# Cross-attention with adaptive layer norm on one core: where ScalarE normalises, when GpSimd takes the roots, and which queue waits for the ring of K operands

## The chip, the cores and the metric

The kernel runs on one core of a Trainium2 chip, in one launch. The metric is the device time of that launch in microseconds (us). Engines are named as in the profile: PE is TensorE (PEld its weight loads), ACT is ScalarE, DVE is VectorE, POOL is GpSimd, SP is SyncE, whose queue issues every DMA here.

## The reference

There are 128 batches, each with 64 query rows, 64 context rows and a condition vector of 128. Query and context rows are layer-normalised, then scaled and biased by vectors made from the condition. Then comes attention with 16 heads of 8 columns, a projection and a residual:

```python
ss = silu(c) @ W_ss + b_ss                     # for x and for the context
h  = (x - mean) / sqrt(var + 1e-5)
xq, xkv = (1 + scale) * h + bias
q = xq @ Wq + bq ;  k, v = split(xkv @ Wkv + bkv)
out = softmax(q k^T / sqrt(8)) v               # per head
y = x + (out @ Wp + bp)
```

## The kernel before, in words

The batches are cut into 16 groups of 8. One group is 512 rows on the free axis (COLS) and is held as four tiles of 128 rows. A software pipeline runs over steps t = -3 to 17 (`steps`, L219). In a full step four groups are in work at once: group t+3 is normalised and transposed, group t+2 is projected to q, k and v and its operands are stacked, the row maxima of group t are taken, and groups t-1 and t-2 are attended (scores, exponentials, values), with the output of t-2 divided, projected and stored.

Every engine has its own program, written out by hand in the order in which it runs, and waits for the others by semaphores. `late` is true from t = 2; `prep` holds for t = -2 to 13; `norm` for t up to 12. So the steps in which all three hold are t = 2 to 12, eleven of them. A step has eight slots, one for each pair of heads; in a slot PE makes transposed scores T (`scores_k`, L830), ACT takes their exponential E (`exp`, L469), PE multiplies E by V into O (`values`, L844), and PE makes untransposed scores S (`scores_q`, L861) whose negated row maxima DVE takes (`maximum`, L675). Slots 0 to 2 finish group t-2 and slots 3 to 7 begin group t-1 (LAG is 3).

These parts of a step matter here:

- **Normalising.** DVE gathers statistics (L576, L587). POOL takes the roots in `root_links` (L351 to L362): var_eps, minus_mean, a power for rstd (L359), and shift. ACT then writes XN with scale rstd and bias shift, four tiles of C and four of X, eight instructions (`normalise`, L457). PE transposes C's at the end of the step and X's at the start of the next, both at L900, into bankC. DVE scales them into cT and xT (L647). PE makes k (L930), q (L940) and v (L969) of them.
- **Splitting q and k into bf16 parts.** DVE adds the bias (`biased`, L656). ACT copies the first part (`first`, L477). POOL subtracts it (`rest`, L389). ACT copies the second part (`middle`, L482). POOL subtracts that for the third (`last_part`, L398 for q, L405 twice for k).
- **Spreading k.** `spread` (L659) copies a part of k into kspread with two DVE copies of 64 partitions (L668): part 0 behind q's `biased`, part 1 behind the maximum of slot 3. Part 2 is written by POOL at L405. SP stacks kspread into KS (`k_stack`, L303) and q's parts into QS (`q_stack`, L311).
- **The K ring.** KS and QS are rings of four. The operand that group t+2 takes over is that of group t-2, whose last scores are those of slot 2 of the same step (semaphore `st_done[7]`). Before the change DVE waits for it at the head of `spread(0)`, in late steps.
- **Eviction of V.** After v's matmuls (L969) ACT copies bankA to VB in four instructions (`v_operand`, L489).
- **Output.** DVE divides O in two halves (`divide`, L683 and L687, into ON). Values of slot 4 wait for the first half; PE's transposes of ON (L1004) wait for the second. DVE writes OT (L776), PE projects it (L1031) into bankA, ACT copies YP (L560), and POOL adds the residual (L435) and prepares the next one (XB, L443).

The orders around the change are as follows, for a late step with `prep` and `norm`:

- POOL: rest(k), rest(q), root_links, last_part(k) (two instructions), last_part(q), nmax (L426, L428), Y, XB.
- ACT: exp 0, nmaxT, exp 1, first(k), exp 2, first(q), exp 3, middle(k), exp 4, middle(q), exp 5, V's eviction, exp 6, C's normalising, X's normalising, exp 7, YP.
- DVE: xT, mean and variance, maximum 0, biased k, maximum 1, biased q, spread 0, maximum 2, divide 0, maximum 3, spread 1, maximum 4, divide 1, maximum 5, OT, maximum 6, maximum 7, cT, statistics.
- SP: nmaxT's DMA, the output, loads of C and X, then k_stack and q_stack of parts 0, 1 and 2 in turn.
- PE: scores 0, scores 1, X's transposes, nmaxT, values 0, maxima 0, k, maxima 1, q, values 1, scores 2, maxima 2, values 2, scores 3, values 3, scores 4, maxima 3 and 4, values 4, scores 5, v, maxima 5, scores 6, values 5, ON's transposes, maxima 6, values 6, scores 7, values 7, maxima 7, C's transposes, projection.

Of the kernel before, what the change touches and what calls it, by code (L numbers as in the profile page):

```python
# [5 lines left out]
def cross_attention_kernel(  # L6
# [58 lines left out]
    HP = NH // 2  # L65
# [22 lines left out]
    with ctx:  # L88
# [3 lines left out]
        def sem(name):  # L92
            return ctx.enter_context(nc.semaphore(name))
# [113 lines left out]
        st_done = [sem(f"st_done{j}") for j in range(HP)]  # L207
# [11 lines left out]
        def steps(eng, step):  # L219

            for t in range(-3, GROUPS + 2):
                step(t, t % RING, load=0 <= t < GROUPS - 4, norm=t + 3 < GROUPS, prep=-2 <= t < GROUPS - 2,
                     maxima=0 <= t < GROUPS, early=1 <= t <= GROUPS, late=t >= 2)

        def since(t, n):

            return t >= n
# [29 lines left out]
        @block.sync  # L259
        def _(sp):  # L260
            sp.dma_start(cnd[:, :], cond).then_inc(cond_in, 16)
            sp.dma_start(C[:, 0], c_g[0]).then_inc(c_first[0], 16)
            sp.dma_start(X[:, 0], x_g[0]).then_inc(x_first[0], 16)
            sp.dma_start(wss[:, 0, :], Wss_q).then_inc(ss_in, 16)
            sp.dma_start(wss[:, 1, :], Wss_kv).then_inc(ss_in, 16)
            sp.dma_start(col_bss[:, 0:2], bss_q.rearrange("(a h) -> h a", a=2),
                         allow_slow_non_contiguous=True).then_inc(bias_in, 16)
            sp.dma_start(col_bss[:, 2:4], bss_kv.rearrange("(a h) -> h a", a=2),
                         allow_slow_non_contiguous=True).then_inc(bias_in, 16)
            sp.dma_start(wq[:, :], Wq).then_inc(w_in, 16)  # L270
            sp.dma_start(wkv[:, :], Wkv).then_inc(w_in, 16)
            sp.dma_start(C[:, 1], c_g[1]).then_inc(c_first[1], 16)
            sp.dma_start(X[:, 1], x_g[1]).then_inc(x_first[1], 16)
            sp.dma_start(col_b[:, 0:1], bq.rearrange("(hp r o) -> r hp o", r=R, o=1),
                         allow_slow_non_contiguous=True).then_inc(col_in, 16)
            sp.dma_start(col_b[:, 1:2], bkv[0:H].rearrange("(hp r o) -> r hp o", r=R, o=1),
                         allow_slow_non_contiguous=True).then_inc(col_in, 16)
            sp.dma_start(col_b[:, 2:3], bkv[H:2 * H].unsqueeze(1),
                         allow_slow_non_contiguous=True).then_inc(col_in, 16)
            for g in range(2, RING):  # L280
                sp.dma_start(C[:, g], c_g[g]).then_inc(c_first[g], 16)
                sp.dma_start(X[:, g], x_g[g]).then_inc(x_first[g], 16)
            sp.dma_start(wp[:, :], Wp).then_inc(wp_in, 16)
            sp.dma_start(bp_all[:, :], bp.partition_broadcast(P)).then_inc(bp_in, 16)
            sp.wait_ge(ones_ready, 1)
            for i in range(RING):
                sp.dma_start(KS[i][SROWS:AROWS, :, :, :],
                             head_ones[2 * HP:6 * HP, :, :, :]).then_inc(kones_in, 16)

            def step(t, ring, load, norm, prep, maxima, early, late):  # L290
                def load_inputs():

                    sp.wait_ge(bstat_ready[0], t + 4)
                    sp.dma_start(C[:, ring], c_g[t + 4]).then_inc(c_in, 16)
                    sp.dma_start(X[:, ring], x_g[t + 4]).then_inc(x_in, 16)

                def k_stack(part):

                    if prep:
                        sp.wait_ge((kspread_ready[0], kspread_ready[1], lo_ready[1])[part], t + 3)  # L300
                        for term in range(TERMS):
                            if K_TERMS[term] == part:
                                sp.dma_start(KS[(ring + 2) % RING][term:SROWS:TERMS, :, :, :],  # L303
                                             kspread[:, part, :, :, :]).then_inc(k_in[part], 16)

                def q_stack(part):
                    if prep:
                        sp.wait_ge((hi_ready, mid_ready, lo_ready)[part][0], t + 3)
                        for term in range(TERMS):
                            if Q_TERMS[term] == part:  # L310
                                sp.dma_start(QS[(ring + 2) % RING][term:SROWS:TERMS, :, :],  # L311
                                             parts[:, 0, part, :]).then_inc(q_in[part], 16)
                if early:

                    sp.wait_ge(mT_ready, t)
                    sp.dma_start(QS[(ring - 1) % RING][SROWS:AROWS, :, :], nmaxT[:, :]).then_inc(m_in, 16)

                if since(t, 3):
                    sp.wait_ge(y_ready, t - 2)
                    sp.dma_start(o_g[t - 3], Y[:, :, :]).then_inc(y_out, 16)  # L320
                if load:
                    load_inputs()
                k_stack(0)
                q_stack(0)
                k_stack(1)
                q_stack(1)
                k_stack(2)
                q_stack(2)

            steps(sp, step)  # L330
            for k in range(2):
                sp.wait_ge(y_part, k + 1)
                sp.dma_start(o_g[GROUPS - 1][:, 2 * k:2 * k + 2, :], Y[:, 2 * k:2 * k + 2, :]).then_inc(y_out, 16)
            sp.wait_ge(y_out, 16 * (GROUPS + 1))
            sp.wait_ge(kones_in, 16 * RING)

        @block.gpsimd
        def _(pool):
# [43 lines left out]
            def step(t, ring, load, norm, prep, maxima, early, late):  # L382
                def rest(i):

                    if prep:
                        if since(t, -1):
                            pool.wait_ge(lo_ready[i], t + 2)
                        pool.wait_ge(hi_ready[i], t + 3)
                        nc.gpsimd.tensor_tensor(qk_res[:, i, :], qk[:, i, :], parts[:, i, 0, :],  # L389
                                                ALU.subtract).then_inc(res_ready[i], 1)  # L390
# [17 lines left out]
                                pool.wait_ge((lo_upper, lo_ready[1])[h2], t + 3)  # L408


                rest(1)
                rest(0)
                if norm and maxima:
                    root_links(t + 3)
                last_part(1)
                last_part(0)
# [33 lines left out]
        def _(act):  # L450
# [20 lines left out]
            def step(t, ring, load, norm, prep, maxima, early, late):  # L471
# [23 lines left out]
                def exp_of_slot(slot):  # L495
                    g, j, behind = attended(t, slot)
                    if early if behind == 1 else late:
                        exp(g, j, since(t, behind + 1))

                def normalised_c():  # L500

                    act.wait_ge(root[-1], t + 4)
                    if prep:
                        act.wait_ge(cT_done, t + 3)
                    normalise(t + 3, (ring + 3) % RING, C, NP, 0, cn_ready)
                    normalise(t + 3, (ring + 3) % RING, C, NP, 1, cn_ready)

                def normalised_x():

                    if prep:  # L510
                        act.wait_ge(xT_done, t + 3)
                    normalise(t + 3, (ring + 3) % RING, X, 0, 0, xn_ready)
                    normalise(t + 3, (ring + 3) % RING, X, 0, 1, xn_ready)
# [25 lines left out]
                    middle(0)  # L539
                if t == -1:  # L540
                    normalised_x()
                exp_of_slot(5)
                if prep:
                    act.wait_ge(v_done, t + 3)
                    if not since(t, -1):
                        act.wait_ge(vb_ready, 2 * RING)
                    if late:
                        act.wait_ge(pv_done[HP - 1], t - 1)
                    v_operand(0)
                    v_operand(1)  # L550
                exp_of_slot(6)
                if norm and maxima:
                    normalised_c()
                    normalised_x()
                exp_of_slot(7)
                if late and t <= GROUPS:
                    act.wait_ge(yp_done, t - 1)
# [8 lines left out]
        def _(dve):  # L566
# [74 lines left out]
            def step(t, ring, load, norm, prep, maxima, early, late):  # L641
# [17 lines left out]
                def spread(part, ready, g):  # L659

                    dve.wait_ge(ready[1], g + 1)
                    if since(g, 1):
                        dve.wait_ge(k_in[part], 16 * K_TERMS.count(part) * g)
                    if part == 0 and late:
                        dve.wait_ge(st_done[HP - 1], t - 1)
                    for h2 in range(2):
                        p = slice(64 * h2, 64 * h2 + 64)
                        ins = nc.vector.tensor_copy(kspread[p, part, :, h2, :], by_batch(parts[p, 1, part, :]))  # L668
                    ins.then_inc(kspread_ready[part], 1)
# [393 lines left out]
```

## Time and profile before

| what | value |
|---|---|
| median of 3 runs | 306.08 us (305.59 to 310.84) |
| time of the profiled execution | 305.26 us |
| its span, first to last instruction | 303.5 us |
| granted TensorE clock, mean | 0.988 |
| busy: PE, DVE, ACT, POOL | 269.9 us (89%), 228.9 us (75%), 194.2 us (64%), 183.9 us (61%) |

The profiled execution's own time is 1.76 us above its span; that is what lies around the first and last instruction. Busy shares are averages over the whole span. The times of single instructions come from the timeline, in us from the start of the span.

### The profile page before, as it was taken

The page shows a single profiled execution, that of the slowest core. Times are in us where ns is not written, and L with a number is a line of the kernel's source. Part 1 is how long each engine was busy: PE and PEld are TensorE (multiplying, and loading weights), DVE is VectorE, ACT ScalarE, POOL GpSimd, SP SyncE. Part 2 cuts the span into 40 slices and gives each one's busy share as a digit, 9 for nine tenths or more (in the row PEclk, how much of TensorE's full clock was granted, in tenths as well). Part 3 has the DMA queues.
Part 4 walks back from the last instruction along what each step waited for, and adds up shares of the span by engine and source line. Part 5 has one row for each costly group of instructions (what it writes and reads, how often), then busy time and mean ns, then how long its engine had stood idle before and what let it go on. Part 6 is the DMA issues. An engine that isn't in the chain of part 4 may idle for free.

```text
span 303.5 us, 13840 instructions
## 1 busy us (share of the span) xinstructions
PE 269.9 (89%) x5771; PEld 205.6 (68%) x5771; DVE 228.9 (75%) x609; ACT 194.2 (64%) x417; POOL 183.9 (61%) x232
## 2 busy tenths in 40 slices
PE   5974599989898999999999999899999998999995
PEld 2631344476868686858686877768686867888673
DVE  7875597689788888888888979797978778657113
ACT  2463647295858586867777786958595865553540
POOL 7849659663848585858576776767676764320210
PEclk9999599999999999999999999999999999999999
DMA  6749989994979888888978797969693949410102
GB/s 170 203 50 201 224 234 240 220 213 118 230 192 211 188 218 213 191 211 198 202 216 194 207 201 196 223 185 235 161 250 86 237 112 239 112 31 14 41 4 69
DMA packets 57309, 52.66 MB, mean 174 GB/s; under 512 B 7072, under 2 KB 44832, under 8 KB 57248
## 3 DMA queue, kind: packets, MB, share of 16 engines
q1 hardware_dynamic: 57248, 51.79, 71.9%
q8 instruction: 45, 0.74, 1.1%
q14 instruction: 16, 0.13, 0.2%
HBM read 9.05 MB, written 4.19 MB: 44 GB/s over the span
## 4 chain that ended last, share of the span: by engine, by line
PE 47%; ACT 22%; DVE 15%; issue 7%; DMA 4%; SPq 2%; POOL 1%; DVEq 0%; ACTq 0%; POOLq 0%
ACT XN L457 12%; PE O L844 10%; PE T L830 7%; ACT VB L489 5%; PE bankC L930 5%; PE bankA L940 5%; PE bankA L969 5%; ACT E L469 4%; PE S L861 4%; DVE kspread L668 4%; DVE nmax L675 3%; PE bankC L900 3%; PE O L801 3%; DVE xT L647 3%; DMA KS<-kspread 2%
## 5 line engine op out<-in xcount | busy, mean ns | idle before, releaser
L469 ACT ACTIVATE E<-T 128x512 f32<-128x512 f32 x128 | 75.6, 593 | 39.5 <-PE T L830 31.6
L675 DVE TENSOR_REDUCE nmax<-S 128x8 f32<-128x512 f32 x128 | 87.2, 685 | 18.0 <-PE S L861 16.9
L844 PE MATMUL O<-VB,E 128*64 128x18 f32 x2048 | 80.8, 211 | 5.5 <-DVE ON L687 4.5
L844 PEld LDWEIGHTS O<-VB,E 128*64 128x64 f32 x2048 | 71.7, 138 | 19.3 <-issue 18.1
L389 POOL TENSOR_TENSOR qk_res<-qk,parts 128x512 f32<-128x512 f32 x32 | 37.2, 1163 | 43.9 <-ACT parts L477 43.9
L830 PE MATMUL T<-QS,KS 100*64 100x64 bf16 x2048 | 55.4, 197 | 1.6 <-ACT E L469 0.5
L861 PE MATMUL S<-KS,QS 96*64 96x128 bf16 x1024 | 50.9, 223 | 0.8 <-DVE nmax L675 0.7
L830 PEld LDWEIGHTS T<-QS,KS 100*64 100x64 bf16 x2048 | 44.3, 112 | 8.8 <-issue 3.9
L861 PEld LDWEIGHTS S<-KS,QS 96*64 96x64 bf16 x1024 | 34.3, 109 | 19.0 <-issue 16.2
L477 ACT ACTIVATE parts<-qk 128x512 bf16<-128x512 f32 x32 | 20.0, 626 | 34.2 <-DVE qk L656 34.2
L405 POOL TENSOR_TENSOR kspread<-qk_res,parts 64x512 bf16<-64x512 f32 x32 | 37.0, 1156 | 2.7 <-DMA KS<-kspread 1.0
L668 DVE COPY kspread<-parts 64x512 bf16<-64x512 bf16 x64 | 29.6, 462 | 8.6 <-DMA KS<-kspread 3.2
L435 POOL TENSOR_TENSOR Y<-YP,XB 128x512 f32<-128x512 f32 x15 | 19.1, 1271 | 28.1 <-ACT YP L560 28.1
L457 ACT ACTIVATE XN<-C,shift,rstd 128x128 f32<-128x128 f32 x64 | 26.2, 481 | 8.8 <-POOL shift L362 8.8
L489 ACT ACTIVATE VB<-bankA 64x256 f32<-64x256 f32 x64 | 25.5, 398 | 8.1 <-PE bankA L969 7.6
L900 PE MATMUL bankC<-ident,XN 128*128 128x128 f32 x112 | 18.7, 290 | 12.3 <-ACT XN L457 12.3
L801 PE MATMUL O<-ident_b 128*128 128x512 bf16 x83 | 25.2, 429 | 1.9 <-POOL ident_b L343 1.9
L359 POOL TENSOR_TENSOR rstd<-var_eps,minus_half 128x8 f32<-128x8 f32 x16 | 26.4, 1652 | 0.0
L457 ACT ACTIVATE XN<-X,shift,rstd 128x128 f32<-128x128 f32 x64 | 26.1, 480 | 0.0
L900 PEld LDWEIGHTS bankC<-ident,XN 128*128 128x128 f32 x112 | 12.3, 143 | 16.1 <-ACT XN L457 14.9
L426 POOL TENSOR_TENSOR nmax_b<-nmax,unit 128x64 bf16<-128x64 f32 x16 | 5.1, 320 | 27.5 <-DVE nmax L675 27.5
L482 ACT ACTIVATE parts<-qk_res 128x512 bf16<-128x512 f32 x32 | 20.1, 631 | 1.6 <-POOL qk_res L389 1.6
(91 smaller groups left out, 368.5 us busy)
## 6 DMA issues: line engine op xcount, KB each, us to landing
KS<-kspread SPq DMA_DIRECT2D x96, 256.0 KB, 5.1
QS<-parts SPq DMA_DIRECT2D x96, 128.0 KB, 4.3
C<-in_ctx_dram SPq DMA_DIRECT2D x16, 256.0 KB, 3.7
X<-in_x_dram SPq DMA_DIRECT2D x16, 256.0 KB, 4.2
out_dram<-Y SPq DMA_DIRECT2D x15, 256.0 KB, 3.0
QS<-nmaxT SPq DMA_DIRECT2D x16, 32.0 KB
KS<-head_ones SPq DMA_DIRECT2D x4, 64.0 KB
out_dram<-Y SPq DMA_DIRECT2D x2, 128.0 KB, 1.9
```

The source lines that it names most:

```text
L389: nc.gpsimd.tensor_tensor(qk_res[:, i, :], qk[:, i, :], parts[:, i, 0, :], ALU.subtract).then_inc(res_ready[i], 1)
L405: nc.gpsimd.tensor_tensor(kspread[p, 2, :, h2, :], by_batch(qk_res[p, 1, :]), by_batch(parts[p, 1, 1, :]), ALU.subtract).then_inc((lo_uppe ...
L457: ins = nc.scalar.activation(XN[:, n0 + n, :], inputs[:, ring, n, :], ACT.Identity, bias=shift[:, ring, n0 + n:n0 + n + 1], scale=rstd[:, ...
L469: nc.scalar.activation(E[:, j % 2, :], T_ps[j % 2][:, :], ACT.Exp, scale=SCALE).then_inc(exp_done[j], 1)
L489: ins = nc.scalar.activation(v_dst[64 * h2:64 * h2 + 64, :, b, :, h2 * HC:h2 * HC + DH], v_src[64 * b:64 * b + 64, :, :, h2, :], ACT.Copy)
L668: ins = nc.vector.tensor_copy(kspread[p, part, :, h2, :], by_batch(parts[p, 1, part, :]))
L675: nc.vector.tensor_reduce(nmax[:, :, j, :].rearrange("p h n -> p n h"), S_ps[j % 2][:, :].rearrange("p (n h k) -> p n h k", n=NP, h=2), AX ...
L801: nc.tensor.matmul(bank[:, :], ident_b[:, :], ident_b[:, :].unsqueeze(1).to_broadcast([P, 4, P]), start=True, stop=True)
L830: ins = nc.tensor.matmul(T_ps[j % 2][64 * h2:64 * h2 + 64, b * L:(b + 1) * L], KS[ring][0:AROWS, j, b, h2 * L:(h2 + 1) * L], QS[ring][0:AR ...
L844: ins = nc.tensor.matmul(O_ps[half][64 * b:64 * b + 64, at:at + VC], E[:, j % 2, (2 * n + b) * L:(2 * n + b + 1) * L], VB[ring][:, 2 * n + ...
L861: ins = nc.tensor.matmul(S_ps[j % 2][64 * b:64 * b + 64, n * 2 * L:(n + 1) * 2 * L], QS[ring][0:SROWS, j, c:c + L], KS[ring][0:SROWS, j, 2 ...
L900: ins = nc.tensor.transpose(bank[:, n * P:(n + 1) * P], XN[:, n0 + n, :], ident[:, :])
```

## The change

It touches four places, all in late steps only. SP waits for `st_done[7]` ahead of the stacking, and DVE no longer does. POOL runs root_links ahead of rest(k) and rest(q). ACT normalises C ahead of exp 5 and V's eviction, and X between exp 6 and exp 7. Steps up to t = 1 keep their order, and so does ACT in steps without `norm`.

```diff
@@ SP
                 if load:
                     load_inputs()
+                if prep and late:
+                    sp.wait_ge(st_done[HP - 1], t - 1)
                 k_stack(0)
                 q_stack(0)
@@ POOL
+                if norm and late:
+                    root_links(t + 3)
                 rest(1)
                 rest(0)
-                if norm and maxima:
+                if norm and maxima and not late:
                     root_links(t + 3)
                 last_part(1)
                 last_part(0)
@@ ACT
-                exp_of_slot(5)
-                if prep:
+                def values_copied():
+
                     act.wait_ge(v_done, t + 3)
                     if not since(t, -1):
                         act.wait_ge(vb_ready, 2 * RING)
                     if late:
                         act.wait_ge(pv_done[HP - 1], t - 1)
                     v_operand(0)
                     v_operand(1)
-                exp_of_slot(6)
-                if norm and maxima:
-                    normalised_c()
-                    normalised_x()
+
+                if prep and late:
+                    if norm:
+                        normalised_c()
+                    exp_of_slot(5)
+                    values_copied()
+                    exp_of_slot(6)
+                    if norm:
+                        normalised_x()
+                else:
+                    exp_of_slot(5)
+                    if prep:
+                        values_copied()
+                    exp_of_slot(6)
+                    if norm and maxima:
+                        normalised_c()
+                        normalised_x()
                 exp_of_slot(7)
@@ DVE
                     if since(g, 1):
                         dve.wait_ge(k_in[part], 16 * K_TERMS.count(part) * g)
-                    if part == 0 and late:
-                        dve.wait_ge(st_done[HP - 1], t - 1)
                     for h2 in range(2):
```

## Rows read from the trace of the kernel before

**Rows 1.** Chain that ended last, 146 to 180 us: by line, and one piece (start, us, what).
```profile
by line: ACT XN L457 19.8%; ACT VB L489 8.7%; ACT E L469 7.8%; issue 7.7%; PE O L844 7.2%; PE T L830 7.1%; PE bankA L969 6.5%; PE bankC L930 6.4%; PE bankA L940 6.2%; PE bankC L900 4.6%; DVE xT L647 4.1%; DVE nmax L675 4.1%; DVE kspread L66
...
152.83 0.28 PE T L830 x16
```

**Rows 2.** Timeline of PE, one step (start, us, engine, line, operation, count, idle before).
```profile
147.13 0.98 PE L830 MATMUL T<-QS,KS 100*64 100x64 bf16 x32
147.67 0.33 PEld L830 LDWEIGHTS T<-QS,KS 100*64 100x64 bf16 x16 [0.21 <-ACT E L469]
148.05 0.66 PE L900 MATMUL bankC<-ident,XN 128*128 128x128 f32 x4
...
152.67 0.42 PE L830 MATMUL T<-QS,KS 100*64 100x64 bf16 x16
...
160.09 0.63 PE L844 MATMUL O<-VB,E 128*64 128x18 f32 x16
...
161.45 0.66 PE L900 MATMUL bankC<-ident,XN 128*128 128x128 f32 x4 [0.48 <-ACT XN L457]
...
162.93 0.98 PE L830 MATMUL T<-QS,KS 100*64 100x64 bf16 x32
```

**Rows 3.** Timeline of ACT, the same step, from the exponential of slot 2.
```profile
153.13 0.60 ACT L469 ACTIVATE E<-T 128x512 f32<-128x512 f32 x1 [0.90 <-PE T L830]
...
155.62 0.64 ACT L482 ACTIVATE parts<-qk_res 128x512 bf16<-128x512 f32 x1
156.52 0.60 ACT L469 ACTIVATE E<-T 128x512 f32<-128x512 f32 x1 [0.27 <-PE T L830]
157.61 1.63 ACT L489 ACTIVATE VB<-bankA 64x256 f32<-64x256 f32 x4 [0.49 <-PE bankA L969]
159.27 0.60 ACT L469 ACTIVATE E<-T 128x512 f32<-128x512 f32 x1
...
162.84 0.58 ACT L469 ACTIVATE E<-T 128x512 f32<-128x512 f32 x1
163.31 0.58 ACT L560 ACTIVATE YP<-bankA 128x512 f32<-128x512 f32 x1
```

**Rows 4.** Timeline of POOL and DVE, the same step: roots, rest(k), and both spreads.
```profile
149.53 1.26 POOL L443 TENSOR_TENSOR XB<-X,bp_all 128x512 f32<-128x512 f32 x1
...
152.38 1.16 POOL L389 TENSOR_TENSOR qk_res<-qk,parts 128x512 f32<-128x512 f32 x1 [1.58 <-ACT parts L477]
...
153.23 0.75 DVE L668 COPY kspread<-parts 64x512 bf16<-64x512 bf16 x2 [0.25 <-PE T L830]
...
155.50 0.20 POOL L355 TENSOR_TENSOR var_eps<-meanvar,eps_all 128x8 f32<-128x8 f32 x1
...
155.83 1.64 POOL L359 TENSOR_TENSOR rstd<-var_eps,minus_half 128x8 f32<-128x8 f32 x1
155.94 0.58 DVE L668 COPY kspread<-parts 64x512 bf16<-64x512 bf16 x2
```

**Rows 5.** Timeline of step 13, which has no roots and no normalising.
```profile
242.25 0.98 PE L830 MATMUL T<-QS,KS 100*64 100x64 bf16 x32
...
247.62 0.42 PE L830 MATMUL T<-QS,KS 100*64 100x64 bf16 x16
...
250.46 2.38 POOL L405 TENSOR_TENSOR kspread<-qk_res,parts 64x512 bf16<-64x512 f32 x2
...
250.89 2.09 DVE L668 COPY kspread<-parts 64x512 bf16<-64x512 bf16 x2
...
254.53 0.63 PE L1004 MATMUL bankC<-ident,ON 128*128 128x128 f32 x4 [0.95 <-issue]
...
256.03 0.63 PE L844 MATMUL O<-VB,E 128*64 128x18 f32 x16
```

**Rows 6.** Timeline of step -2: a spread that begins just ahead of rest(k).
```profile
18.65 1.45 DVE L668 COPY kspread<-parts 64x512 bf16<-64x512 bf16 x2 [1.28 <-ACT parts L477]
18.76 1.19 POOL L389 TENSOR_TENSOR qk_res<-qk,parts 128x512 f32<-128x512 f32 x1 [2.34 <-ACT parts L477]
```

## Prediction

> **What bounds the kernel now.** I read the chain of waits first, then the timeline of one full step engine by engine, then the odd steps at either end. PE is busiest, but the chain of a full step runs through ACT: its largest share is the normalising [rows 1]. The full step repeats every 15.80 us (162.93 less 147.13 [rows 2]), and eleven of them (t = 2 to 12) are changed. In such a step PE waits in two places for the ACT block between the exponentials of slots 6 and 7. It sits idle 0.48 us ahead of C's transposes at 161.45, and scores of slot 1, at 147.67, wait for the exponential of slot 7, which stands behind eight normalising instructions. Scores that wait for nothing let the next instruction follow 0.28 us on (the piece of the chain at 152.83 [rows 1]). From scores 0 to X's transposes PE now takes 0.92 us (148.05 less 147.13 [rows 2]), where two such and the 0.07 us of lag before an fp32 matmul would be 0.63. So the second wait is worth 0.29. Together PE could win 0.48 + 0.29 = 0.77 us in a step.
>
> **ACT.** Nothing is added or removed; eight instructions move. From the exponential of slot 6 to that of slot 7 are 3.57 us (162.84 less 159.27 [rows 3]), of which the exponential has 0.49, so four tiles take 1.54. Behind the copy of q's middle part ACT now idles 0.27 + 0.49 = 0.76 us, waiting for scores 5 and for v [rows 3]. C's 1.54 us goes there. Counted from middle(q), which starts at 155.62 and takes 0.64: C's tiles can start at 156.15 (0.53 on, as neighbours overlap by about 0.1), exp 5 at 156.15 + 1.54 = 157.69, the eviction 0.49 on at 158.18, and exp 6 1.66 on (159.27 less 157.61 [rows 3]) at 159.84, where it is at 159.27 now: 0.57 later. The trace has no such order, so I bound this: 0.57 - 0.1 if the lags shrink, 1.54 if no idle time were left to fill. Exp 6 ends at 160.44, and values of slot 7, at 160.09 now, would start near 160.49: 0.40 us later. In exchange slot 7's exponential comes at 161.87 in place of 162.84, ahead of what PE then needs, and both waits above are gone. ACT alone would give this step: scores 2 to exp 2 is 0.46 (153.13 less 152.67), exp 2 to exp 6 is 159.84 - 153.13 = 6.71, its own 0.60 and 0.05 of lag, values 7 to scores 0 of the next step is 162.93 - 160.09 - 0.48 = 2.36 (I take 2.31, as maxima 7 to the transposes then runs without a gap), and scores 0 to scores 2 is 152.67 - 147.13 - 0.29 = 5.25. The sum is 15.38, 0.42 less than now.
>
> **DVE and SP.** The wait for the K ring costs DVE 0.25 us ahead of spread 0 [rows 4], and goes. SP takes the same wait; it had to wait for the copy behind it anyway, so the DMAs of part 0 start no later for it. Behind SP's wait stand all six stackings, which need parts that come later still; the loads, the output and nmaxT's DMA stand ahead of it. This is worth at most 0.25 on values of slot 4, which wait for the first division, and nothing where ACT or the next point sets the step. I take nothing.
>
> **POOL.** The same four small instructions move. They take from 155.50 to the first L405, 2.27 us, the power 1.64 of it [rows 4]. POOL is free from 150.79, when XB ends, to 152.38, 1.58 us by that row. The roots want 2.27, so rest(k) would start at 153.06 in this step. YP's copy no longer stands behind slot 7's exponential: it started at 163.31 and could at about 163.05, when its matmuls end, so Y, XB and the roots are 0.26 earlier. Against scores 2, which come 0.29 earlier, rest(k) starts at +0.37 us after the change and -0.29 before. Its reader, middle(k) on ACT, has slack (it ends at 153.54 by its row, and ACT, which starts exp 2 at 153.13, has that, first(q) and exp 3 to do at about 0.5 each before it comes to middle(k) at 154.6), so this delay is hidden, with 0.4 us to spare. rest(q) waits for first(q) as before.
>
> What then stands beside what is the point. DVE's copies for a spread are short when POOL is idle or in the power: two take 0.58 us at 155.94, inside the power of 155.83 to 157.47 [rows 4]. Beside a large POOL instruction they are not: a copy ends only when POOL's instruction has, and the second meets POOL's next. In step 13 there are no roots, so last_part(k) follows rest(q) at once, at 250.46, and spread 1 at 250.89 takes 2.09 us in place of 0.58 [rows 5]. PE then idles 0.95 us ahead of ON's transposes at 254.53, because maximum 4 and the second division are late, where in a full step it does not wait there. **With the roots moved to the front, every full step becomes like step 13**: rest(q) is followed at once by last_part(k), and spread 1 falls into it. That is the price of this edit, eleven times.
>
> The Trainium skill, "SBUF — State Buffer", on the shared port pair, says that VectorE in a two-port mode and GpSimd lock the pair against each other, that whoever starts first holds it for its whole instruction, and that the other fully blocks. Step 13 agrees (2.09 us); the power does not, for the copies inside it are short (0.58 us). By that page the roots' present place would cost spread 1 about 1.1 us of the power's 1.64, which would leave the swap nearly free and the step at ACT's 15.38; the measured 0.58 decides, and the sum goes by it.
>
> Spread 0: its first copy can start at 152.98, +0.31 us after scores 2 (+0.23 if DVE's overlap of neighbours is counted), and rest(k) now starts at +0.37. That is the picture of step -2, where a copy starts 0.11 ahead of rest(k), the first passes, the second is held, and the two take 1.45 us [rows 6], so they would end at +1.7, against 153.98, +1.31, now. Values 4 come about 0.4 later. It stays hidden if POOL sets the end of spread 1, as below. The cost of this collision is between 0 (the copies pass) and one more POOL instruction (1.16 us).
>
> **The sum.** In step 13 scores 2 to ON's transposes is 254.53 - 247.62 = 6.91 us, and from there to values 7 it is 1.50 [rows 5]. This length is set by first(q), rest(q), last_part(k), the held copies, maximum 4 and the division, none of which the change shortens, and a later spread 0 does not lengthen it as long as spread 1 starts before last_part(k)'s first instruction ends. With scores 0 to scores 2 at 5.25 and values 7 to scores 0 at 2.31 the step is 5.25 + 6.91 + 1.50 + 2.31 = 15.97 us. Values 7 are at 13.66 from the step's start and slot 6's exponential ends at 13.02 (5.25 + 0.46 + 6.71 + 0.60), so ACT is not what decides. Counted the other way: 15.80 - 0.48 - 0.29 + 0.95 = 15.98. So it is 0.17 to 0.18 us more in a step, and 11 x 0.18 = 2.0 us in all. Step 13 gains the 0.29 that step 2 lacks, which is in the count of eleven. Against the profiled execution's 305.26 us this is 307.3. The median of the runs shown is 0.8 higher, so I predict 308.0 for the median. A measurement of this kernel tells about 2% (6.1 us) from no change, so this is a forecast of no difference.
>
> **Rivals.**
> (a) ACT sets the step: 15.38, 11 x 0.42 = 4.6 us less, 301.5. It needs the held spread 1 to stay off the path. For it: DVE has idle time behind maximum 5. Against it: the 0.95 us in step 13, in just this arrangement. Chance 0.12.
> (b) Neither port nor ACT decides, and PE runs without its waits: 15.80 - 0.77 = 15.03, 8.5 us less, and with the 0.25 of the K ring up to 11: 297.6 to 295. For it: PE is 89% busy and would just keep its pace. Against it: (a)'s ACT chain too would have to be shorter than its rows. Chance 0.07.
> (c) rest(k) gets ahead of spread 0. The margin is only 0.06 to 0.14 us. Both copies are then held, the second starts at about +1.67 (0.37 + 1.16 + 0.14 of lag) and takes 0.29, and rest(q), due at +1.72 (in step 13 last_part(k) starts at 250.46, +2.84, and rest(q) 1.12 ahead of it), starts 0.25 later; so does everything that hangs on it: 16.2, 4.6 us more, 310.7. Chance 0.15.
> (d) Slower: in that same place rest(q) wins against the second copy. Spread 0 ends one instruction later (1.16 us), spread 1, at +3.27 now (155.94) and +3.65 by my count, starts at +4.9, after the first half of last_part(k) is over (+2.84 and half of 2.38, +4.0). It is then held by the second half and by last_part(q), one instruction further than in step 13. 15.97 + 1.2 = 17.2, 11 x 1.4 = 15 us more, 321. It decides once spread 1 starts more than 0.36 us later than I have it. For it: POOL would have no gap between large instructions. Against it: rest(q) waits for first(q), so there is a gap. Chance 0.18.
> The change does do what it says: C's normalising needs roots that are done 3 us before it.
>
> **How the numbers follow.** My forecast has 0.48. The range must hold the unknown of each term (0 to 1.16 at spread 0, 0.2 of lags) and leave out at most 2 in 10, so it goes from below (a) to above (c), 300.5 to 314.0, and leaves out (b) and most of (d). Faster by over 2% is (b): 0.07. Slower is (d): 0.18. The rest is 0.75.
>
> **What would show it.** Right: a full step of about 16.0 us; no idle time ahead of C's transposes; scores 1 without a wait on the exponential; spread 1 at about 2 us beside L405 in steps 2 to 12, with POOL's root series ending ahead of rest(k); idle time of near 1 us ahead of L1004 in each; spread 0 near 1.4 us. Wrong: spread 1 at 0.6 us; values 7 waiting for the exponential of slot 6 (then (a)); a full step near 17 us with L398 beside spread 1 (then (d)); spread 0 with both copies held (then (c)).

## The result and the profile after

The changed kernel takes 308.23 us (median of 8 runs), the kernel before 307.4 us in its 8 runs. The ratio is 1.0054 with a 95% interval of 1.003 to 1.0078: slower by half a per cent, which is about 1.7 us and inside the 2% that counts as no difference. A few executions of each kernel had a lower granted clock and took longer, so the ratio leaves them out and is not that of the two medians. The forecast was 308.0. The profiled execution took 308.34 us over a span of 306.6, against 305.26 over 303.5.

A full step, from projection to projection, is 15.98 us after and 15.80 before. These are the two windows: start and end, length, then busy us and count of instructions of PE, PEld, DVE, ACT and POOL, and at the end the granted clock, the DMA share and GB/s. Kernel after:

```profile
147.77:163.75 15.98, 14.68 (x355) 11.83 (x354) 14.87 (x38) 11.81 (x27) 11.05 (x13) 1.00 0.86 203
```

The same stretch of the kernel before:

```profile
146.15:161.95 15.80, 14.70 (x356) 11.88 (x355) 13.29 (x37) 11.94 (x27) 11.02 (x14) 1.00 0.86 209
```

PE, ACT and POOL are as busy as before and the clock is full in both. Only DVE, the third pair of numbers, has 1.58 us more, with the same work to do. The groups of the profile say in which line. Of the kernel after (before: 29.6 us, mean 462 ns, for the same 64 copies):

```profile
L683 DVE COPY kspread<-parts 64x512 bf16<-64x512 bf16 x64 | 50.8, 794 | 5.2 <-DMA KS<-kspread 2.4 <-ACT parts L481 1.7 <-ACT parts L486 0.6
```

The timeline of the kernel after, one full step, with the instructions that answer to [rows 2 to 4]:

```profile
148.75 0.69 PE L845 MATMUL T<-QS,KS 100*64 100x64 bf16 x32
149.38 0.66 PE L915 MATMUL bankC<-ident,XN 128*128 128x128 f32 x4
...
154.02 0.42 PE L845 MATMUL T<-QS,KS 100*64 100x64 bf16 x16
154.22 0.20 POOL L364 TENSOR_TENSOR shift<-minus_mean,rstd 128x8 f32<-128x8 f32 x1
...
154.25 1.50 DVE L683 COPY kspread<-parts 64x512 bf16<-64x512 bf16 x2
...
154.38 1.21 POOL L391 TENSOR_TENSOR qk_res<-qk,parts 128x512 f32<-128x512 f32 x1
...
156.86 2.39 POOL L407 TENSOR_TENSOR kspread<-qk_res,parts 64x512 bf16<-64x512 f32 x2
...
157.34 0.65 PE L859 MATMUL O<-VB,E 128*64 128x18 f32 x16 [0.39 <-DVE ON L702]
157.50 1.64 ACT L461 ACTIVATE XN<-C,shift,rstd 128x128 f32<-128x128 f32 x4
157.71 1.69 DVE L683 COPY kspread<-parts 64x512 bf16<-64x512 bf16 x2
...
160.95 0.63 PE L1019 MATMUL bankC<-ident,ON 128*128 128x128 f32 x4 [0.55 <-issue]
161.17 0.60 ACT L473 ACTIVATE E<-T 128x512 f32<-128x512 f32 x1
...
162.45 0.63 PE L859 MATMUL O<-VB,E 128*64 128x18 f32 x16
...
163.26 0.66 PE L915 MATMUL bankC<-ident,XN 128*128 128x128 f32 x4
```

Read it as follows. Both waits for ACT are gone: C's transposes at 163.26 have no idle time, and from scores 0 to X's transposes PE takes 0.63 us (149.38 less 148.75) where it took 0.92. In their place PE stands 0.55 us idle ahead of ON's transposes at 160.95. Spread 1, at 157.71, lies inside the two L407 of POOL (L405 before) and takes 1.69 us in place of 0.58. Spread 0, at 154.25, starts 0.13 us ahead of rest(k); its first copy passes, the second is held (1.16 us long), and the two take 1.50 us in place of 0.75. Values of slot 4, at 157.34, come 3.32 us after the scores of slot 2 (154.02), where before it was 2.90 us (scores 2 at 152.67 [rows 2]):

```profile
155.57 0.65 PE L844 MATMUL O<-VB,E 128*64 128x18 f32 x16 [0.37 <-DVE ON L687]
```

The span grew by 3.1 us, which splits by the projections of each step: 0.3 lies ahead of the first changed step, 0.44 in step 2, 2.00 in steps 3 to 12 (0.17 to 0.20 each, one of them 0.30), minus 0.28 in step 13, and 0.61 in step 14, whose cause is open. The kernel of experiment five has this step at 12.07 us in one execution and at 11.48 in another, and the kernels here at 12.08 and 11.47, so it need not belong to the change. Steps 2 to 13 therefore carry 2.2 us; the rest is in steps whose order is unchanged, and the timed runs show 1.7.

### The profile page after: what moved, and what is told of

Same layout as the page of the kernel before. It is cut to its first block, busy times and chain, and to the rows that moved or that the text cites. A ratio compares the mean times of both kernels' runs of the same rounds, so it can differ in the third digit from the quotient of the medians.

```text
span 306.6 us, 13852 instructions
## 1 busy us (share of the span) xinstructions
PE 272.0 (89%) x5771; PEld 206.7 (67%) x5771; DVE 246.1 (80%) x609; ACT 193.0 (63%) x417; POOL 184.5 (60%) x232
## 4 chain that ended last, share of the span: by engine, by line
PE 54%; DVE 21%; issue 13%; DMA 5%; SPq 3%; ACT 3%; POOL 1%; DVEq 0%; POOLq 0%; ACTq 0%
PE O L859 13%; PE S L876 8%; PE T L845 6%; DVE bstat L593 6%; PE bankC L945 5%; PE bankA L955 5%; PE bankA L984 5%; DVE kspread L683 4%; DMA KS<-kspread 3%; DVE nmax L690 3%; PE bankC L1019 3%; PE O L816 3%; DVE xT L664 2%; PE bankA L1046 2%; DVE cT L664 2%
## 5 line engine op out<-in xcount | busy, mean ns | idle before, releaser
L876 PE MATMUL S<-KS,QS 96*64 96x128 bf16 x1024 | 53.2, 223 | 2.6 <-DVE nmax L690 2.2
L683 DVE COPY kspread<-parts 64x512 bf16<-64x512 bf16 x64 | 50.8, 794 | 5.2 <-DMA KS<-kspread 2.4
L845 PE MATMUL T<-QS,KS 100*64 100x64 bf16 x2048 | 53.3, 197 | 0.5 <-ACT E L473 0.5
L845 PEld LDWEIGHTS T<-QS,KS 100*64 100x64 bf16 x2048 | 43.4, 112 | 6.5 <-issue 3.5
L407 POOL TENSOR_TENSOR kspread<-qk_res,parts 64x512 bf16<-64x512 f32 x32 | 37.0, 1157 | 3.4 <-DMA KS<-kspread 1.7
L984 PE MATMUL bankA<-wkv,cT 128*128 128x128 f32 x128 | 19.3, 296 | 1.9 <-DVE qk L673 1.9
```

The source lines that it names most:

```text
L407: nc.gpsimd.tensor_tensor(kspread[p, 2, :, h2, :], by_batch(qk_res[p, 1, :]), by_batch(parts[p, 1, 1, :]), ALU.subtract).then_inc((lo_uppe ...
L845: ins = nc.tensor.matmul(T_ps[j % 2][64 * h2:64 * h2 + 64, b * L:(b + 1) * L], KS[ring][0:AROWS, j, b, h2 * L:(h2 + 1) * L], QS[ring][0:AR ...
L876: ins = nc.tensor.matmul(S_ps[j % 2][64 * b:64 * b + 64, n * 2 * L:(n + 1) * 2 * L], QS[ring][0:SROWS, j, c:c + L], KS[ring][0:SROWS, j, 2 ...
L984: ins = nc.tensor.matmul(A_ps[:, n * H:(n + 1) * H], cT[:, t % 2, n * P:(n + 1) * P], wkv[:, H:2 * H], start=True, stop=True)
```

## The experiments

All times of a step below are read from the projections of neighbouring full steps in the middle of the span. Ratios are to the kernel before. Scores 2 and values 4 are PE's scores of slot 2 and its values of slot 4, and a time with a plus sign is counted from the start of scores 2.

**One: the roots alone.**

```diff
+                if norm and late:
+                    root_links(t + 3)
                 rest(1)
                 rest(0)
-                if norm and maxima:
+                if norm and maxima and not late:
                     root_links(t + 3)
```

> The kernel before with one edit: in late steps the roots stand ahead of rest(k) on GpSimd; ScalarE's order and the wait for the K ring stay as they were. Theory (the held spread): the copies of spread 1 meet L405 and take about 2 us in place of 0.58, PE idles about 0.95 us ahead of ON's transposes, and ScalarE's block between slots 6 and 7, which is not delayed by this, is then ready when PE comes, so its 0.48 and 0.29 us of waits vanish by themselves. The step is 15.80 + 0.95 - 0.48 - 0.29 = 15.98 us, the same as with the whole change, 2 us over the kernel before. Rival (ScalarE's new order is what costs and the roots are free): 15.80 us and no difference.

Measured: ratio 1.024 (1.0196 to 1.0284), a step of 16.45 us. Both expectations missed; the edit costs 0.65 us a step, not 0.18. The timeline of this kernel:

```profile
188.49 0.42 PE L832 MATMUL T<-QS,KS 100*64 100x64 bf16 x16
...
188.85 1.16 POOL L389 TENSOR_TENSOR qk_res<-qk,parts 128x512 f32<-128x512 f32 x1
189.05 1.41 DVE L670 COPY kspread<-parts 64x512 bf16<-64x512 bf16 x2 [0.25 <-PE T L832]
190.21 1.26 POOL L389 TENSOR_TENSOR qk_res<-qk,parts 128x512 f32<-128x512 f32 x1 [0.20 <-ACT parts L479]
...
192.05 0.65 PE L846 MATMUL O<-VB,E 128*64 128x18 f32 x16 [0.39 <-DVE ON L689]
192.42 1.56 DVE L670 COPY kspread<-parts 64x512 bf16<-64x512 bf16 x2
```

With the ring's wait still on DVE, spread 0 begins 0.20 us behind rest(k). Its first copy is held, 1.10 us long, and the second, a short one of 0.29, follows only then and runs into rest(q), which takes 1.26 us in place of 1.16. Values 4 fall to +3.56 us (192.05 less 188.49; +2.90 before), and in ACT's old order that lateness runs through scores 5, v, V's eviction and exp 6, with the whole normalising block behind it, into the step: the chain of waits of this run goes by spread 0, values 4, v, V's eviction, exp 6, the normalising and exp 7. So it is spread 0 that costs here, and spread 1 hides behind ACT.

**Two: the K ring's wait alone.**

```diff
+                if prep and late:
+                    sp.wait_ge(st_done[HP - 1], t - 1)
                 k_stack(0)
...
-                    if part == 0 and late:
-                        dve.wait_ge(st_done[HP - 1], t - 1)
```

> The kernel before with one edit: SP's queue waits for the K ring and VectorE does not. Theory (the held copy): in the kernel before the first copy of spread 0 ends 0.14 us after rest(k) on GpSimd ends, whenever it began, so starting it 0.25 us earlier brings nothing: spread 0 grows from 0.76 to about 1.0 us, values of slot 4 start where they did, and the step stays 15.80 us. Rival (the wait was on the path and is gained): 0.25 us in a step, 15.55, 3 us in all.

Measured: ratio 1.001 (0.9982 to 1.0039), a step of 15.80 us. In the timeline spread 0 starts earlier and takes 1.09 us in place of 0.75, while values 4 keep their place:

```profile
184.52 1.17 POOL L391 TENSOR_TENSOR qk_res<-qk,parts 128x512 f32<-128x512 f32 x1 [1.57 <-ACT parts L479]
185.04 1.09 DVE L668 COPY kspread<-parts 64x512 bf16<-64x512 bf16 x2
...
187.73 0.65 PE L844 MATMUL O<-VB,E 128*64 128x18 f32 x16 [0.38 <-DVE ON L687]
```

Spread 0 ends at 186.13, 0.44 us behind rest(k)'s end (185.69), as it did before (153.98 less 153.54 [rows 4]). The wait that was removed had hidden a second one, for POOL.

**Three: the roots and the ring together**, ACT in its old order (both diffs above).

> The kernel before with two edits: the roots ahead of rest(k), and the wait for the K ring on SP's queue; ScalarE's order as before. In the run with the roots alone spread 0 began 0.20 us behind rest(k), both its copies were held, values 4 came at +3.56 us after scores 2 (before: +2.90) and the whole of that went through scores 5, V's eviction and exp 6 into the step: 16.45 us. Theory: without the ring's wait the first copy starts just ahead of rest(k) and passes, so spread 0 ends about 0.3 us earlier, values 4 are at about +3.25 and the step is 16.1 us. So the ring's edit, worth nothing alone, is worth 0.3 us here, and ScalarE's order the last 0.15. Rival (the ring's wait is worth nothing in any company): 16.45 us.

Measured: ratio 1.0167 (1.01 to 1.0234), a step of 16.20 us. Now the first copy passes, as in the kernel after:

```profile
188.22 1.49 DVE L670 COPY kspread<-parts 64x512 bf16<-64x512 bf16 x2
...
188.35 1.21 POOL L391 TENSOR_TENSOR qk_res<-qk,parts 128x512 f32<-128x512 f32 x1
...
191.30 0.65 PE L846 MATMUL O<-VB,E 128*64 128x18 f32 x16 [0.39 <-DVE ON L689]
```

Values 4 are at +3.31 us. The ring's edit, worth 0.00 alone, is worth 0.25 us a step beside the roots. ACT's order then brings 16.20 to 15.98.

**Four: ACT's order alone**, POOL and the ring as before.

```diff
-                exp_of_slot(5)
-                if prep:
-                    ...
-                exp_of_slot(6)
-                if norm and maxima:
-                    normalised_c()
-                    normalised_x()
+                if prep and late:
+                    if norm:
+                        normalised_c()
+                    exp_of_slot(5)
+                    values_copied()
+                    exp_of_slot(6)
+                    if norm:
+                        normalised_x()
```

> The kernel before with one edit: ScalarE normalises C ahead of exp 5 and V's eviction, X between exp 6 and exp 7; GpSimd's order stays. Theory: C's tiles want the shift, which comes 1.7 us after ScalarE gets there (157.81 against 156.15), so exp 5, the eviction and exp 6 are 1.7 us later than with the roots first. ScalarE sets the step: 15.38 + 1.7 = 17.1 us, 14 us more in all. Spread 1 stays at 0.58 us beside the power. Rival (there is enough slack behind exp 5): about 15.4 us, 4 us less than before.

Measured: ratio 1.0691 (1.0591 to 1.0791), a step of 17.09 us. The wait has the place and nearly the length that was expected:

```profile
191.45 0.20 POOL L362 TENSOR_TENSOR shift<-minus_mean,rstd 128x8 f32<-128x8 f32 x1
191.69 1.65 ACT L457 ACTIVATE XN<-C,shift,rstd 128x128 f32<-128x128 f32 x4 [1.60 <-POOL shift L362]
```

So the roots must be early for C to be normalised early; the parts of the change can't be taken apart. In time it is 21 us, where eleven steps of 1.29 make the 14 that were expected. The granted clock was 0.957 to 0.967 in the runs compared, and 0.978 to 0.989 in those of the kernel before, so the step above, read where the clock was 1.00, is the better measure.

**Five: after, with POOL waiting for spread 1.** This takes the neighbour away and leaves everything else.

```diff
                 def last_part(i):
                     if prep:
                         pool.wait_ge(mid_ready[i], t + 3)
+                        if i == 1 and late and norm:
+                            pool.wait_ge(kspread_ready[1], t + 3)
```

> The kernel after with one edit: in steps 2 to 12 GpSimd waits for spread 1 to be done before it begins last_part(k). Theory: without a large GpSimd instruction beside it spread 1 takes 0.58 us, the 0.5 to 1 us of idle time ahead of ON's transposes goes, GpSimd loses about 2.3 us of its 3.7 us of idle time and nobody waits for it; the step is then set by ScalarE, from exp 2 to exp 6, at about 15.4 us. That is 0.6 us a step less than after, about 6 us, and 4 to 5 us below the kernel before. Rival (the order of the divisions and not the port sets ON's transposes): spread 1 stays long or PE's wait moves, and the step stays at 15.98 us.

Measured: ratio 0.9877 (0.9835 to 0.992). It was measured again:

> The kernel after with one edit, GpSimd waiting for spread 1 ahead of last_part(k), once more in more rounds. The step is 15.40 us, 0.40 below the kernel before and 0.58 below the kernel after; eleven times 0.40 are 4.4 us, a ratio to the kernel before near 0.986. The rival, that a gain in the steps is given back at the end of the kernel, would have a ratio near 1.

Measured: ratio 0.9832 (0.9798 to 0.9866), a step of 15.38 to 15.40 us, 302.04 us in the median. In the timeline of the second run spread 1 is short again, ON's transposes don't wait, and ACT's block follows on itself:

```profile
151.91 0.42 PE L847 MATMUL T<-QS,KS 100*64 100x64 bf16 x16
...
155.21 0.65 PE L861 MATMUL O<-VB,E 128*64 128x18 f32 x16 [0.39 <-DVE ON L704]
155.38 1.64 ACT L463 ACTIVATE XN<-C,shift,rstd 128x128 f32<-128x128 f32 x4
155.58 0.58 DVE L685 COPY kspread<-parts 64x512 bf16<-64x512 bf16 x2
156.29 2.38 POOL L409 TENSOR_TENSOR kspread<-qk_res,parts 64x512 bf16<-64x512 f32 x2 [1.50 <-issue]
156.92 0.58 ACT L475 ACTIVATE E<-T 128x512 f32<-128x512 f32 x1
157.39 1.62 ACT L495 ACTIVATE VB<-bankA 64x256 f32<-64x256 f32 x4
...
158.20 0.66 PE L1021 MATMUL bankC<-ident,ON 128*128 128x128 f32 x4
...
159.04 0.60 ACT L475 ACTIVATE E<-T 128x512 f32<-128x512 f32 x1
...
159.73 0.63 PE L861 MATMUL O<-VB,E 128*64 128x18 f32 x16
```

POOL waits 1.50 us, and nobody waits for POOL. One added wait turns a change that costs 0.5% into one that gains 1.7%. The step of 15.98 was thus spread 1 beside L405.

The step of 15.38 is also the prediction's sum for ACT, but ACT alone does not set it. From values 4 (155.21) to values 7 (159.73) are 4.52 us, and PE waits for nothing in them; the kernel before has the same 4.52 (155.57 to 160.09 [rows 2]). Exp 6 ends at 159.64, 0.09 us before values 7 start. The chain of waits of this run passes DVE's statistics and xT, k and q on PE, spread 0, the first division and values 4, then PE alone, and ACT nowhere. So values 4 at +3.30, late by spread 0, lead to the same 15.4 as the prediction's count for ACT, and the two lie within 0.1 us of each other.

**Six: after, with spread 1 one place later on DVE**, behind maximum 4 in place of ahead of it.

```diff
-                if prep:
+                if prep and not late:
                     spread(1, mid_ready, t + 2)
                 maximum_of_slot(4)
+                if prep and late:
+                    spread(1, mid_ready, t + 2)
```

> The kernel after with one edit: in late steps spread 1 stands behind maximum 4 in place of ahead of it. Theory (a copy that meets a large GpSimd instruction is held to its end, each copy by the next one): spread 1 now starts after the first half of L405 is over, is held by the second half and then by L398, and ends about 1.2 us later; maximum 4 is out of its way (0.6 us), so ON's transposes come about 0.6 us later and the step is 16.6 us. Rival (the copies merely run slower beside GpSimd's work, in proportion): spread 1 takes about 1.7 us as in the kernel after, ON's transposes come at the same time, and the step is 16.0 us.

Measured: one run, 314.75 us, a step of 16.63 us:

```profile
192.08 2.39 POOL L407 TENSOR_TENSOR kspread<-qk_res,parts 64x512 bf16<-64x512 f32 x2
...
193.51 2.35 DVE L683 COPY kspread<-parts 64x512 bf16<-64x512 bf16 x2
...
194.55 1.16 POOL L400 TENSOR_TENSOR parts<-qk_res,parts 128x512 bf16<-128x512 f32 x1
```

The two copies end at 195.86, 0.15 us behind L400's end (195.71). The first copy took 1.10 us and the second 1.23. The length of a copy is set by the end of POOL's instruction and not by a rate.

**Seven and eight: what sets 15.4.** On the kernel of experiment five, only two of C's tiles stand ahead of exp 5:

```diff
                     if norm:
-                        normalised_c()
+                        normalise(..., C, NP, 0, cn_ready)
                     exp_of_slot(5)
                     values_copied()
                     exp_of_slot(6)
                     if norm:
+                        normalise(..., C, NP, 1, cn_ready)
                         normalised_x()
```

> The kernel with GpSimd waiting for spread 1, and of C's four tiles only two ahead of exp 5, the other two behind exp 6. Two tiles are 0.77 us, just ScalarE's 0.76 us of idle time there, so exp 6 is no longer late for ScalarE's own sake. Theory: spread 0, held by rest(k), still puts values 4 at about +3.3 us after scores 2, and that goes through scores 5, v and the eviction to values 7 at +7.84; the step is 5.25 + 7.84 + 2.31 = 15.4 us, as with all of C in front. Rival (ScalarE's tiles were all that held the step): about 15.0 us.

Measured: ratio 0.9876 (0.9808 to 0.9945), a step of 15.44 us. Relieving ACT alone gave nothing, as expected: values 4 start at 185.62 with 0.39 us of wait for the division, +3.31 after scores 2, behind a spread 0 of 1.50 us. So without ACT's lateness the step is no shorter, and this is the test that spread 0 alone is enough for 15.4. Then spread 0 was moved on DVE behind the first division, ahead of maximum 3:

> As the kernel with C's tiles in halves and GpSimd waiting for spread 1, and spread 0 moved on VectorE behind the first division. Theory: values 4 no longer wait for the division, spread 0's held copies fall behind it; the second division then comes about 0.5 us late for ON's transposes, and the step is 5.25 + 7.6 + 2.31 = 15.15 us, 0.65 us a step or 7 us below the kernel before. Rival (spread 0 is off the path, and ScalarE or PE sets 15.4): 15.4 us.

Measured: ratio 0.9931 (0.9882 to 0.9979). The four steps from 84 to 146 us, up to which the granted clock was 1.00, take 15.34 to 15.70 us. Both expectations missed. A new wait had come in, at scores of slot 3, the first of a group, 0.6 to 0.8 us in these steps:

```profile
123.27 0.33 PEld L853 LDWEIGHTS T<-QS,KS 100*64 100x64 bf16 x16 [0.77 <-DMA QS<-nmaxT]
123.27 0.44 PE L853 MATMUL T<-QS,KS 100*64 100x64 bf16 x16 [0.67 <-DMA QS<-nmaxT]
```

A later spread 0 makes all six stackings on SP's queue later. One step's stacking was still being issued until 150.08, and nmaxT's DMA of the next step went out behind it, at 150.12, about 2.8 us into the step in place of 2.0.

**Nine: spread 0 reached through POOL.** On the kernel of experiment seven, POOL's XB is put off to the next step, behind last_part(q), so that the roots and rest(k) come earlier:

```diff
+                if 3 <= t <= GROUPS - 2:
+                    residual(t - 1)          # XB of group t + 1
                 if maxima:
...
-                if prep:
-                    ...  XB[:, (ring + 2) % RING] ...
+                if prep and not late:
+                    residual(t)
```

> As the kernel with C's tiles in halves and GpSimd waiting for spread 1, and in late steps GpSimd's XB moved from behind Y to the next step's place behind last_part(q), where GpSimd idles. That takes 1.35 us from ahead of the roots, so they start when the statistics are there, rest(k) starts about 0.6 us earlier than now and ends about 0.35 us earlier relative to spread 0. Theory (spread 0, held to the end of rest(k), sets the step through values 4 and V's eviction): values 4 move from about +3.3 to about +3.0 us after scores 2, and the step goes from 15.44 to about 15.1 us. Rival (something else, VectorE's statistics ahead of xT or ScalarE's block, sets 15.44): the step stays at 15.4 us.

Measured: ratio 0.9765 (0.9722 to 0.9808), 300.13 us in the median, a step of 15.15 us, the best of all and as expected (whether it is faster by the 2% that counts stays open, as the interval holds 0.98):

```profile
149.71 1.16 POOL L400 TENSOR_TENSOR qk_res<-qk,parts 128x512 f32<-128x512 f32 x1
...
150.11 1.21 DVE L692 COPY kspread<-parts 64x512 bf16<-64x512 bf16 x2
...
152.91 0.65 PE L868 MATMUL O<-VB,E 128*64 128x18 f32 x16 [0.39 <-DVE ON L711]
```

Spread 0 ends at 151.32 and values 4 are at +3.03 (scores 2 are at 149.88). From there to values 7 are 4.52 us again. A spread 0 that ends earlier thus gives the step 0.29 us, with ACT's work and order those of experiment seven. This version beats both kernels.

## Why the prediction was right, point by point

**Right: the bound and the two waits.** Both waits for ACT's block went, by 0.48 and 0.29 us, and the scores 0 to X's transposes are the 0.63 us of the prediction.

**Right: spread 1.** The arrangement of step 13 came eleven times. Spread 1 took 1.69 to 1.78 us in ten of them and 1.98 in the first, less than the 2 us of the prediction, because it started later beside an L405 (L407 after) that ended where it does in step 13: at +5.38 us, against +5.36. PE's idle time ahead of ON's transposes is 0.55 us where the prediction's second count had 0.95, because values 4 were themselves 0.4 us later and took that part of it; the length from scores 2 to ON's transposes is 6.93 us (160.95 less 154.02) against 6.91, and that length is what the sum used. The step is 15.98 against 15.97 to 15.98. Experiments five and six show that the neighbour on POOL is the cause: taken away, the step is 15.4; met one place later, it is 16.63.

**Right: spread 0 in this company.** It started 0.13 us ahead of rest(k), took 1.50 us (1.45 in step -2), and values 4 came at +3.32. It is hidden: in step 13 of the kernel before values 4 were at +2.91 and ON's transposes at +6.91, here they are at +3.32 and +6.93. It is hidden behind spread 1 only. With POOL waiting, spread 0 is on the chain that sets 15.38, and that this equals ACT's 15.38 is partly luck. Rival (c), in which rest(k) is first, happened in two of the eleven steps (spread 0 at 74.21 and 202.55, 0.40 and 0.20 us behind rest(k)), and the second of them cost 0.17 us like the others (16.32 against 16.15). In experiment one it is the rule. There rest(q) was not 0.25 us late, as (c) has it: it started at +1.72 as before, took 0.10 longer, and last_part(k) started at +2.95 in place of the +2.84 of step 13. What cost the step was values 4 in ACT's old order.

**Small slips that the sum does not feel.** By the prediction's own figures rest(k) would start at +0.42 us (153.06 less 0.26, less 152.38) and not at +0.37; it started at +0.36, and on that margin (c) turns. A lock held for the whole power would cost spread 1 about 1.4 us by its rows (held to 157.47, then 0.15 and 0.29, so an end at 157.91 for 156.52) and not 1.1.

**Right, but said too narrowly: the ring.** It was taken at nothing. That holds alone (experiment two), and in the finished kernel the reason is not only that the step is set elsewhere: without it spread 0 would probably be the one of experiment one. That is argued: the roots and ACT's order without the ring's edit were not run. Beside the roots in ACT's old order it is worth 0.25 us a step. The parts do not add: alone they are +0.65, 0.00 and +1.29 us a step, together +0.18.

**Missed: where the lateness of values 4 goes when ACT's order is old.** That is no step of the prediction, but the expectation of experiment one carried the prediction's "stays hidden" over to a kernel without ACT's edit. In the kernel after it is hidden only because C's tiles stand ahead of exp 5 and V's eviction, so that scores 5 and v are not what ACT waits for.

**The size in time.** Eleven steps were to cost 2.0 us; steps 2 to 13 cost 2.2. That the profiled executions differ by 3.1 comes from 0.3 us ahead of the changed steps and 0.61 in step 14. Why the start of the kernel and step 14 differ was not tried. That the median came out within 0.3 us of 308.0 is luck in part: the forecast adds 0.8 us for the median over the profiled execution of the kernel before, and after the change the median is 0.1 below it.

## What to carry to other kernels

When an instruction is moved, look at what then stands beside the neighbours it used to separate: here the small root series was the gap in which a DVE copy ran at full pace, and closing it cost more than the move gained. A last step or a first step of the same pipeline that lacks one stage is a free experiment, since it shows an arrangement that the change will make the rule. Before a wait is counted as a gain, ask what would hold the instruction next; and where two engines collide and one has idle time, one wait on the idle one may be the cheapest cure. And where a sum comes out right, follow the chain of waits all the same: 15.38 was the length of ACT's work, and the step of that length went by DVE and PE.

## What the runs showed of the hardware

A bf16 copy of 64x512 on DVE takes 0.29 us alone, and beside a GpSimd tensor_tensor of 512 columns one that starts behind it lasts until about 0.15 us after that instruction ends, wherever it began: 1.23 us for one copy beside L400 (experiment six), 1.69 and 2.35 us for two beside L407 and what follows. A copy that starts 0.13 us ahead passes in 0.32. A second copy meets GpSimd's next instruction, which has already started. Beside the power on 8 columns, 1.64 us long, two copies take 0.58 us in every full step of the kernel before: this long GpSimd instruction with little data does not hold them. Whether that is due to the little data or to the operation was not tried. The collision goes both ways but unequally: rest(k) grew from 1.16 to 1.21 us and rest(q) from 1.16 to 1.26. The Trainium skill, "SBUF — State Buffer", section "Who interferes with whom", describes for a VectorE instruction in a two-port mode and GpSimd a lock that the first to start holds for its whole instruction. The copies beside the tensor_tensor runs agree with that, with the 0.15 us; rest(k) behind a copy grew by less than that copy (0.05 us for 0.32), and the power does not agree.
